# Attention on one core: softmax denominators as extra columns of the value matmul, reciprocal by logarithm and exponential

### What is the reference?

```python
def _attn(q, k, v, mask):                       # H=16, HD=8
    s = jnp.einsum('bqhd,bkhd->bhqk', q, k) / np.sqrt(HD)
    a = jax.nn.softmax(jnp.where(mask, s, finfo.min), axis=-1)
    return jnp.einsum('bhqk,bkhd->bqhd', a, v)
x = x + g_msa * (_attn(rope(q), rope(k), v, attn_mask) @ attn_out_W)   # 128 keys
x = x + g_x   * (_attn(qc, kc, vc, cond_kv_mask) @ co_W)               # 77 keys
x = x + g_mlp * mlp(norm(x))
x = x + _attn(q, k, v) @ Wp + bp                                       # 77 keys
```

### Which lines change?

- `values` has one set of matmuls: a head's block of 32 columns in `vz` now holds 8 value columns and 8 columns of ones, at 0 or 16 by the head's parity. The two heads of a unit pair up in 32 rows, and the unit's p picks columns 0 to S or S to 2S of the bank. The ones are written once in the setup. The L488 matmuls are gone.
- DVE reads the bank twice per step (`read_out`): a `stream_shuffle` of 128x256 that puts each denominator on the rows of its values (`den`), and a copy of 128x256 (`vv`).
- ACT makes the reciprocal in place as exp(-ln(den)), two activations of 128x256 (`invert`), after the exponential of the even unit two units later.
- POOL makes the product `vv` times 1/`den`, 128x256, into `ot` (`normalise`), one unit after that.
- The output projection has two matmuls of 512 columns in place of one, one for each p, with weights `wo` whose other rows are zero; they are loaded in the same number of transfers, after a memset.
- `turn_max` and `values` wait for the read-out of the bank (`po_read`) and no longer for the product.
- The stationary operand of L468 is a 64x1 column broadcast over the keys in place of a stored copy.

```diff
@@ values (PE)
                 for hh in (2 * p, 2 * p + 1):
                     for g in range(4):
-                        t.matmul(bank[32 * g:32 * g + 32, 0:S], c.vz[0:nk, i % 2, j, g, 32 * hh:32 * hh + 32],
-                                 c.p[0:nk, hh, S * g:S * g + S], start=hh == 0, stop=hh == 3, skip_group_check=True)
-                    for g in range(4):
-                        m = t.matmul(bank[32 * g:32 * g + 32, S:2 * S], c.ones_z[0:nk, hh, :],
-                                     c.p[0:nk, hh, S * g:S * g + S], start=False, stop=hh == 3, skip_group_check=True)
+                        m = t.matmul(bank[32 * g:32 * g + 32, S * p:S * p + S], c.vz[0:nk, i % 2, j, g, 32 * hh:32 * hh + 32],
+                                     c.p[0:nk, hh, S * g:S * g + S], start=hh == 0, stop=hh == 2 * p + 1, skip_group_check=True)
@@ project (PE)
-                    m = t.matmul(bank[:], wo, c.ot[:, i % 2, :], start=True, stop=True)
+                    for p in range(2):
+                        m = t.matmul(bank[:], wo[:, p, :], c.ot[:, i % 2, p, :], start=p == 0, stop=p == 1)
@@ turn_max, and values alike (PE)
-                    pe.wait_ge(out_ready, step - 1)
+                    pe.wait_ge(po_read, step - 1)
@@ DVE, odd u
-            def normalise(step):
-                v.reciprocal(c.rden[:], bank[:, S:2 * S]).then_inc(inverted, 1)
-                v.tensor_tensor(c.ot[:, i % 2, S * j:S * j + S], bank[:, 0:S], c.rden[:], ALU.mult).then_inc(out_ready, 1)
+            def read_out(step):
+                dve.wait_ge(pv_done, 2 * step + 2)
+                if step >= 2:
+                    dve.wait_ge(out_ready, step - 1)
+                v.stream_shuffle(c.den[:, step % 2, :], bank[:, 0:2 * S], DEN_ROWS).then_inc(den_here, 1)
+                v.tensor_copy(c.vv[:, step % 2, :], bank[:, 0:2 * S]).then_inc(po_read, 1)
@@ ACT, even u, behind exponentials(u)
+            def invert(step):
+                act.wait_ge(den_here, step + 1)
+                den = c.den[:, step % 2, :]
+                a.activation(den, den, ACT.Ln).then_inc(inverted, 1)
+                act.wait_ge(inverted, 2 * step + 1)
+                a.activation(den, den, ACT.Exp, scale=-1.0).then_inc(inverted, 1)
+                if u % 2 == 0 and in_range(u - 4):
+                    invert((u - 4) // 2)
@@ POOL, odd u
+            def normalise(step):
+                pool.wait_ge(inverted, 2 * step + 2)
+                pool.wait_ge(po_read, step + 1)
+                p.tensor_tensor(c.ot[:, i % 2, :, S * j:S * j + S], c.vv[:, step % 2, :].rearrange("q (p n) -> q p n", p=2),
+                                c.den[:, step % 2, :].rearrange("q (p n) -> q p n", p=2), ALU.mult).then_inc(out_ready, 1)
+                if u % 2 == 1 and in_range(u - 5):
+                    normalise((u - 5) // 2)
```

More of the change, by code:

```diff
@@ L42 @@
 SLOTS = 8
+DEN_ROWS = [16 * (r // 16) + HD + r % HD for r in range(32)]
 VEC_ROW = {"L0_xcond_adaLN_b": 0, "L1_xcond_bss_q": 9, "L1_xcond_bss_kv": 11, "L0_xcond_norm1_w": 13,
@@ L84, in setup_phase @@
     made, masks, mask_ps = s("su_made"), s("su_masks"), s("su_mask_ps")
-    steps = s("su_steps")
+    steps, cleared = s("su_steps"), s("su_cleared")
     n_loads = [0]
@@ L103, in _ @@
             load(c.wp_in[:], ins["L1_xcond_Wp"])
-            for dst, name in ((c.w0[:, 0, :], "L0_xcond_attn_out_W"), (c.w0[:, 4, :], "L0_xcond_co_W"), (c.wp[:], "L1_xcond_Wp")):
-                rows = ins[name].rearrange("(cc g e) n -> cc g e n", cc=2, g=4)
+            sp.wait_ge(cleared, 1)
+            for n, name in enumerate(("L0_xcond_attn_out_W", "L0_xcond_co_W", "L1_xcond_Wp")):
+                rows = ins[name].rearrange("(p g a e) n -> g a e p n", p=2, g=4, a=2)
                 for g in range(4):
-                    for cc in range(2):
-                        load(dst[32 * g + 16 * cc:32 * g + 16 * cc + 16, :], rows[cc, g])
+                    for a in range(2):
+                        load(c.wo[32 * g + 16 * a:32 * g + 16 * a + HD, n, :, :], rows[g, a])
             load(c.wss[:, 0, :], ins["L1_xcond_Wss_q"])
@@ L137, in _ @@
             v = nc.vector
+            v.memset(c.wo[:], 0.0).then_inc(cleared, 1)
             v.memset(c.mean[:], 1.0 / D)
@@ L142, in _ @@
             v.memset(c.parts[:], 0.0)
-            v.memset(c.nm[:], 0.0)
-            v.memset(c.ones_z[:], 0.0).then_inc(steps, 1)
+            v.memset(c.nm[:], 0.0).then_inc(steps, 1)
             dve.wait_ge(steps, 1)
             for hh in range(4):
-                v.memset(c.ones_z[:, hh, HD * hh:HD * hh + HD], 1.0)
+                at = 32 * hh + 16 * (hh % 2) + HD
+                v.memset(c.vz[:].rearrange("p r b g n -> p (r b g) n")[:, :, at:at + HD], 1.0)
             dve.wait_ge(eyed, 7)
@@ L573, in _ @@
                     maxima(u + AHEAD)
-                if in_range(u - 2) and u % 2 == 1:
-                    normalise((u - 3) // 2)
+                if in_range(u - 2) and u % 2 == 1 and u >= 3:
+                    read_out((u - 3) // 2)
                 if not rotate and u - 1 in slot_jobs:
@@ L652, in split_maxima @@
                 p.tensor_tensor(nm[:, :, 2, :], twice(c.negrest[:]), nm[:, :, 1, :], ALU.subtract).then_inc(max_split, 1)
+            def normalise(step):
+                i, j = step // G, step % G
+                pool.wait_ge(inverted, 2 * step + 2)
+                pool.wait_ge(po_read, step + 1)
+                if j == 0 and i >= 2:
+                    pool.wait_ge(pj_full, number["o", i - 2] + 1)
+                p.tensor_tensor(c.ot[:, i % 2, :, S * j:S * j + S], c.vv[:, step % 2, :].rearrange("q (p n) -> q p n", p=2),
+                                c.den[:, step % 2, :].rearrange("q (p n) -> q p n", p=2), ALU.mult).then_inc(out_ready, 1)
             def turn(i, x):
```

41 lines of the change are left out of this document (18 added, 23 removed).

### Where does the old version spend its time?

One profiled execution on the slowest core, in us unless ns is written; L12 is line 12 of the kernel. 1 busy time (PEld: TensorE's weight loads), 2 busy tenths in 40 slices (PEclk: granted clock), 3 DMA queues, 4 the chain that ended last, 5 costly groups with the idle time before them and its releaser, 6 DMA issues. The chain is left out here.

```text
span 1620.1 us, 55423 instructions
## 1 busy us (share of the span) xinstructions
PE 1446.9 (89%) x24000; PEld 891.7 (55%) x24000; DVE 902.3 (56%) x1580; ACT 783.1 (48%) x1308; POOL 557.4 (34%) x1213
## 2 busy tenths in 40 slices
PE   2585999999999998499999999889988499999996
PEld 1532555555555563166666666534433277777774
DVE  4263566666656655455656665462238366666664
ACT  0171344344343435355555555474347366666653
POOL 0005454454453420244444443001110355555430
PEclk9997999999999999799999999899999799999996
DMA  2503424334234220234444333000000444445423
GB/s 77 148 1 69 89 54 87 74 60 99 56 78 82 54 54 1 53 75 87 86 86 82 76 75 70 2 1 0 1 0 1 81 90 86 88 94 106 94 50 105
DMA packets 136356, 104.15 MB, mean 64 GB/s; under 512 B 14105, under 2 KB 135858, under 8 KB 136114
## 3 DMA queue, kind: packets, MB, share of 16 engines
q1 hardware_dynamic: 136114, 100.62, 30.3%
HBM read 9.08 MB, written 4.19 MB: 8 GB/s over the span
## 5 line engine op out<-in xcount | busy, mean ns | idle before, releaser
L534 DVE TENSOR_REDUCE negmax<-ps_nat 128x8 f32<-128x616 f32 (+1 forms) x384 | 361.4, 941 | 371.5 <-PE ps_nat L438 150.8
L619 ACT ACTIVATE p<-ps_st 128x1024 f32<-128x1024 f32 (+1 forms) x256 | 261.4, 1021 | 256.3 <-PE ps_st L468 254.6
L485 PE MATMUL ps_po<-p,vz 77*32 77x128 f32 (+1 forms) x6144 | 318.7, 279 | 2.3 <-issue 0.7
L488 PE MATMUL ps_po<-p,ones_z 77*32 77x128 f32 (+1 forms) x6144 | 310.0, 273 | 0.0
L646 POOL CAST nm<-negmax 128x32 bf16<-128x32 f32 x192 | 40.2, 209 | 527.9 <-DVE negmax L534 527.8
L544 DVE RECIPROCAL rden<-ps_po 128x128 f32<-128x128 f32 x192 | 182.1, 948 | 11.4 <-PE ps_po L488 11.4
L619 ACT ACTIVATE p<-ps_st,key_bias 77x1024 f32<-77x1024 f32 x128 | 142.0, 1110 | 94.9 <-PE ps_st L468 94.8
L488 PEld LDWEIGHTS ps_po<-p,ones_z 77*32 77x32 f32 (+1 forms) x6144 | 185.0, 110 | 0.2 <-issue 0.2
L427 PE MATMUL ps_nat<-stacks 64*128 64x77 bf16 (+1 forms) x3072 | 133.4, 207 | 50.2 <-DMA stacks<-parts 43.6
L485 PEld LDWEIGHTS ps_po<-p,vz 77*32 77x32 f32 (+1 forms) x6144 | 153.5, 109 | 39.0 <-issue 4.2
L427 PEld LDWEIGHTS ps_nat<-stacks 64*128 64x128 bf16 x3072 | 77.7, 96 | 156.6 <-issue 142.3
(11 more groups left out here) (142 smaller groups left out, 1976.6 us busy)
## 6 DMA issues: line engine op xcount, KB each, us to landing
stacks<-parts SPq DMA_DIRECT2D x512, 128.0 KB, 3.1
stacks<-parts SPq DMA_DIRECT2D x256, 77.0 KB, 2.6
p<-in_x_dram SPq DMA_DIRECT2D x16, 256.0 KB
out_dram<-p SPq DMA_DIRECT2D x16, 256.0 KB, 2.3
p<-in_ctx_dram SPq DMA_DIRECT2D x16, 154.0 KB
ht<-in_L_xcond_adaLN_W_dram SPq DMA_DIRECT2D x1, 576.0 KB
w<-in_L_xcond_mlp_W_dram SPq DMA_DIRECT2D x2, 256.0 KB
wqkv<-in_L_xcond_qkv_W_dram SPq DMA_DIRECT2D x1, 192.0 KB
```

The costliest lines, as they stand in the source:

```text
L485: t.matmul(bank[32 * g:32 * g + 32, 0:S], c.vz[0:nk, i % 2, j, g, 32 * hh:32 * hh + 32], c.p[0:nk, hh, S * g:S * g + S], start=hh == 0, st ...
L488: m = t.matmul(bank[32 * g:32 * g + 32, S:2 * S], c.ones_z[0:nk, hh, :], c.p[0:nk, hh, S * g:S * g + S], start=False, stop=hh == 3, skip_g ...
L534: v.tensor_reduce(c.negmax[:, step % 2, 8 * p:8 * p + 8].rearrange("p (h g) -> p h g", h=2), c.nat_pair[:].rearrange("p (h n) -> p h n", h ...
L619: a.activation(c.p[0:nk, 2 * p:2 * p + 2, :].rearrange("p h n -> p (h n)"), c.st_pair[0:nk, :], ACT.Exp, bias=bias).then_inc(exped, 1)
```

### What were the times without the change?

| | us |
|---|---|
| median of 3 runs | 1622.41 (1619.9 to 1622.75) |
| the profiled execution's own time | 1621.99 |
| its span, first to last instruction | 1620.1 |

### What was predicted before the run?

TensorE's busy time and, in xa and ca's even units, the exponential-hop-scores chain were taken as the bound. 1622.0 - 93.0 let through + 4.1 phase ends + 4.1 first and last units = 1537, stated as 1538 us; range 1515 to 1573.

### What happened to the run time?

New time over old: 0.965, so faster.

The changed kernel takes 1564.97 us (median; 1563.82 to 1567.28) against 1622.01 for the kernel before in the same measurement: a ratio of 0.965, 95% interval 0.9635 to 0.9669, 57 us less where 84 were forecast. That is inside the range, but outside the 1525 to 1550 of the forecast itself; it lies in the first rival, new waits in ca and xa.

A forecast was written before the change was run, and what follows sets the result against it.

The forecast's parts named there:

- the first rival: In ca and xa, late ScalarE work or late stack transfers make new waits: 1550 to 1575 us, chance 0.25.
- ScalarE's new work: Logarithm and exponential of 128x256 after an even unit's exponential: 0.8 us a pair, fitting under TensorE's odd unit, cost nothing.
- The bound of 38 us: Other end for ScalarE's new work: up to 0.3 us in each pair of xa and ca, 2 x 64 x 0.3.
- What gets through, phase by phase: Gain after TensorE's savings meet the chain: 42.7 us in sa, 35.7 in ca, 14.6 in xa, together 93.0.
- exponential, hop and scores: Least time from one exponential to the next: 1.78 us in xa, 1.87 in ca; sa's least 2.30.
- Output matmul: Second float32 matmul of 512 columns in each group's output projection on TensorE: adds 0.85 us a group.
- the undecided 0.06 us: VectorE's read-out of 0.86 us against 0.80 hidden before turn_max; the missing 0.06 was left out.
- GpSimd's product: Product of 256 columns on GpSimd: 0.7 us, at no price in the middle of a phase.
- second half of the rival: Stack transfers for natural in xa: 2 us of margin all used up, each 0.5 us late costing 8 us.
- The ends: Phase ends: 4.39 us from shuffle to addition against 2.57, started 0.44 earlier; +1.4 a phase, +4.1 together.

The follow-up runs named there:

- both last: Changed kernel with the inverse as ScalarE's last work of the even unit and GpSimd's product behind the splits: 1540.75 us, 0.950; with output matmuls shared over two units, 0.948.
- the copies first: Changed kernel with the four copies of the values into vz ahead of the inverse on ScalarE: 1542.19 us, ratio 0.950.
- product-last kernel: Changed kernel with copies of the values ahead of the inverse, inverse ahead of the casts, and GpSimd's product behind the splits: 1543.91 us, ratio 0.953.

### Why was the prediction right, and where its size was off?

The table has the time from a phase's first exponential to its last, in the profiled executions:

| us | sa | ca | xa | sum | span |
|---|---|---|---|---|---|
| before | 459.20 | 342.13 | 295.27 | 1096.6 | 1620.1 |
| changed | 421.57 | 318.52 | 292.16 | 1032.3 | 1562.2 |
| both last | 418.79 | 307.96 | 280.31 | 1007.1 | 1539.6 |

- **The failed step: "ScalarE's new work ... I take its cost as nothing."** Its size was right (0.405 + 0.417 and a hop of 0.03, with the overlap 0.76; forecast 0.8), and so was its effect on the exponentials (unit 4 of xa takes 2.55 us, forecast 2.6, and the odd unit makes it up). It asked only whether the next exponential comes in time. It did not ask what else waits for ScalarE: `values` of unit 0 waits for the copies of L601, which the inverse pushes back by its whole length. That is 0.75 a group in ca and 0.75 in xa with all else equal, 24 us. Taking it away gave 23, and putting it into the kernel before cost 20. The bound of 38 us held it, but by another mechanism than the text had: up to 0.3 us in each of four pairs was allowed for, and 0.75 in one pair came. That the two are of like size, and the time so inside the range, is luck.
- **What gets through, phase by phase.** With the copies and the product out of the way (both last) the phases give 1096.6 - 1007.1 = 89.5 us; the forecast was 93.0 less 4.1 for first and last units, 88.9. Groups: 26.86, 19.61, 17.72 against 26.83, 19.50, 17.70. The rule that an even unit can't fall under exponential, hop and scores is shown by the run without the denominators, at 1.78 us in xa and at 1.87 in ca, as forecast.
- **Output matmul**: 0.85 forecast, 0.85, 0.86 and 0.80 by the run with one.
- **VectorE**: shuffle 446 ns, copy 407 ns (forecast 430 each). It doubled at nearly no cost, so the undecided 0.06 us was rightly left out. The Trainium skill (VectorE: DVE Perf Modes, the perf-mode tier table) has the one-element-a-cycle rate for a shuffle, by which 256 columns came to an estimated 0.4 to 0.5 us; the trace agrees with 0.446. A plain share of the page's time for 2048 columns would be an estimated 0.30 us, so the estimate held a fixed part that the prediction did not spell out.
- **GpSimd's product**: 727 ns (forecast 700), and at the changed kernel's place it costs nothing that these runs can tell. "Nothing in the middle of a phase" was right only with the inverse early: with it late, the same product held up the splits, and moving it behind them gave 22 us.
- **The stacks** (second half of the rival): the forecast found no margin in xa and gave 8 us for each 0.5. It was right that nothing is left: by the table above xa had 11.3 us where some 9.5 are needed, 1.8 to spare (the prediction had 2, with the landing rounded down from 1427.66 + 3.1 = 1430.8), and the change takes 1.7 of them, 2.4 with the values mended by the copies first. The changed kernel mostly escapes, since its late values make a group 0.75 longer. The kernels that mend the values meet it.
- **The ends**: +4.1 forecast outside the first and last exponentials. The span less the sum grew by 6.5 us, by 9.0 in both last. The last output projection is a reason (timeline of PE at the end of xa, then a window there, columns as in the earlier trace rows):

```profile
1529.20 3.75 PE L408 MATMUL ps_pj<-ot,wo 128*128 128x512 f32 x4 [2.36 <-POOL ot L667]
```

```profile
1528.00:1533.00 5.00, 3.75 (x4) 1.18 (x4) 0.00 (x1) 0.26 (x1) 0.72 (x1) 0.50 0.01 2
```

It waits 2.36 us for the product and then runs at half the clock: from the shuffle at 1526.92 to the addition at 1533.00 are 6.1 us, forecast 4.39, before 2.57. Shuffle, inverse and product came as forecast, 2.28 us to the start of the matmuls; what the sum mis-sized is the matmuls, 3.75 us at half clock, where the same four take 1.98 in the middle of xa.
- **The rest of the 57**: sa's last full group took 27.96 us, against 25.18 in both last, with one wait of 2.4 us and a stretch at half clock behind it (below). So of the 25 us between the sums of changed and both last, the values are about 20 (the 10.6 of ca, and 0.70 in each of 13 groups of xa), this is 2.8, and 2.7 are left in xa, 1.5 of them in the one group with the stretch at 1475.

Of the kernels that do all the work, the best are the two with both last, at 0.948 and 0.950; with the copies first alone it is 0.950 as well. These runs can't put them in order: they scatter by 10 us, with the stretches of half clock in other places in each trace. Whether a shorter way for the transfers would bring the 1537 of the forecast every time was not tried.

### What carries over to other kernels?

Work added to an engine with time to spare is not free because its next critical instruction still fits: list everything queued behind it on that engine and ask of each who waits for it. Work that waits for something belongs behind work that does not, on every engine that it passes: the inverse behind the copies and casts on ScalarE, the product behind the splits on GpSimd; moving the inverse last by itself took back with one hand what it gave with the other, 1562 against 1565 us. Moving only the four copies ahead of the inverse already gave as much as these runs can tell from the best. And a margin that several engines share (split of k to unit 4) is best measured once across all variants.

### What did the runs show of the hardware?

A wait in the middle of a phase can cost more than its length. Timeline of PE late in the changed kernel's sa, then windows, columns as in the earlier trace rows (the granted clock is the last column but two):

```profile
544.28 0.64 PE L489 MATMUL ps_po<-p,vz 128*32 128x128 f32 x16
547.35 0.61 PE L431 MATMUL ps_nat<-stacks 64*128 64x128 bf16 x8 [2.42 <-DMA stacks<-parts]
```

```profile
546.00:547.00 1.00, 0.00 (x0) 0.00 (x0) 0.00 (x0) 0.20 (x1) 0.72 (x1) 1.00 0.45 104
547.00:548.00 1.00, 0.65 (x9) 0.49 (x10) 0.00 (x0) 0.00 (x0) 0.00 (x0) 0.59 0.00 0
548.00:549.00 1.00, 1.00 (x3) 0.32 (x3) 0.04 (x1) 0.00 (x0) 0.00 (x0) 0.50 0.07 16
...
551.00:552.00 1.00, 1.00 (x14) 0.53 (x7) 0.00 (x0) 0.83 (x1) 0.00 (x0) 1.00 0.00 0
```

TensorE idles 2.42 us, and with its next work the granted clock falls from 2.4 to 1.2 GHz for some 3.5 us; eight `natural` matmuls show 0.61 us in place of 0.40. The kernel with the copies first has nearly the same wait at the same place, and its clock stays (timeline of PE, then a window):

```profile
548.33 0.40 PE L431 MATMUL ps_nat<-stacks 64*128 64x128 bf16 x8 [2.37 <-DMA stacks<-parts]
```

```profile
548.00:552.00 4.00, 3.67 (x47) 2.07 (x48) 1.90 (x4) 1.02 (x1) 0.02 (x1) 1.00 0.02 4
```

Its group takes 26.45 us and not 27.96, so the stretch at half clock cost 1.5. The clock fell behind shorter waits too, in the kernel with the inverse last and the product first behind one of 1.05 us and one of 0.64:

```profile
1292.98 0.42 PE L465 MATMUL ps_st<-stacks 64*77 64x128 bf16 x8 [1.05 <-ACT p L624]
...
1294.83 0.44 PE L431 MATMUL ps_nat<-stacks 64*128 64x77 bf16 x8 [0.64 <-issue]
...
1297.07 3.78 PE L408 MATMUL ps_pj<-ot,wo 128*128 128x512 f32 x4
```

```profile
1294.00:1302.00 8.00, 7.37 (x85) 4.05 (x81) 2.07 (x5) 3.52 (x8) 5.51 (x10) 0.57 0.23 42
```

There the output projection took 3.78 us; in undisturbed groups it takes 1.98. The changed kernel has the one in sa and three in xa (1247 to 1251, 1475 to 1479, 1496 to 1500), the kernel before none in the middle of a phase. The last two of xa stand behind waits for the late values, 0.81 us each; the other eleven such waits between 1260 and 1500 brought none. Nor did 1.78 us for the stacks at 1445 in the product-last kernel, or 2.61 us at 1300 in the one with the doubled shuffle. What decides between the two is open.
